# Key tops as rows and a single program ahead of the aggregation blocks, and filler rows written before the last blocks, in a graph-and-attention layer with a top-2 expert FFN

## The chip, the cores and the metric

One Trainium2 chip, one core. The metric is the device time of one launch in microseconds (us), lower is better. Three runs of the kernel before gave 1747.1 us (median), 1746.41 and 1747.79.

## The reference, cut to what matters

6250 nodes of 256 channels, 200000 edges sorted by destination, everything in float32:

```
xn = layernorm(x)
# graph branch: degree, dinv = rsqrt(in-degree + 1), h = xn @ W
gnn = prelu(segment_sum(h[src] * dinv[src] * dinv[dst], dst) + b)      # self loops included
# attention branch with linear cost, 4 heads of 32
q, k, v = split(xn @ W_qkv);  k = softmax(k, over the nodes);  q = q * 32 ** -0.5
mix = (q @ (k^T @ v per head)) @ W_out + b_out
x = x + gnn + mix
# FFN: 8 experts of 512, top 2 of each row by the gate logits of layernorm(x)
y = layernorm(x);  x = x + sum over the two picked e of w_e * (relu(y @ W1[e] + b1[e]) @ W2[e] + b2[e])
```

## The kernel before, in words

The nodes are 49 blocks of 128 rows (the last has 106). The program is a row of parts; between two of them all engines meet at a barrier.

**Part 1 (0 to 132 us)** loads x, computes the layernorm scales, counts in-degrees by matmul, and projects the first 35 blocks.

**Part 2 (132 to 212.5 us).** For each block b, ScalarE (ACT) runs `project_act` for the 14 blocks still to be projected: `scale` (L326), the copy of the transposed rows (L338) and `keep`, which copies h (L343) and keys and values (L344) out of PSUM. `project_pe` on TensorE (PE) makes these products (L363 for h, L366 for the values, L369 for the keys, which come out transposed: channels on the partitions). Then h * dinv is split in three bfloat16 parts: ACT rounds the first (`first_part`, L886), VectorE (DVE) takes the rest (L812) and casts the second (L802), GpSimd (POOL) subtracts for the third (L844). `rest_buf` is a ring of 7 blocks, so the rest of b waits for the third part of b - 7. The blocks go by sevenths: seven groups c of seven blocks. DVE also reduces the keys of a seventh to one number per partition (L807). In the same program POOL issues 21 of 49 indirect loads of edge lists (L755). At its end stands DVE's L834.

**Part 3** runs a general path if a flag says that the edges are irregular; here it is only read and skipped. DVE, PE, POOL and SP (the queue that issues DMAs) each read the flag.

**Part 4 (215.4 to 277.6 us)** makes the attention context and the node lists. Per quad of four blocks: ACT takes exp of transposed keys (L1071, the bias is the top of each channel), PE transposes them back (L1146), DVE copies (L1083), PE multiplies keys with values and keys with ones, accumulating over all blocks (L1154, L1156). Per seventh: `split_lists` on DVE (L1090, L1091, L1094 twice, L1099, L1101 twice) makes masked low and high parts of the list entries, for both halves of a pair of nodes side by side; `stack` on PE (L1165) turns them with the matrix `fold`; `keep_lists` on DVE (L1107) writes them to `lists`. POOL issues the other 28 list loads. At the end a short chain over DVE and PE makes `mix_w` (L1124 to L1138).

**Part 5, the blocks (278.2 to 1306 us).** For each block DVE makes one-hot matrices (L1327), PE multiplies them to an adjacency slab (L1434), ACT keeps it (L1291), and PE multiplies the slab with the three parts of all 49 source blocks (L1477). The first slab has to be made before the first L1477. PE starts step s with `mixed` (L1445), which needs `load_block` of block s (L1051, L1052, issued by SP). In step s DVE works on block s - 1: residual (L1338 on), normalisation, gate, and `slots`, which ends with the places of its rows in the region of each expert (L1399). POOL then scatters the rows to `x_rows` (L1279). SP stores the block (L1253) and, once that store has landed, loads block s + 1. `normal` of block b waits for the scatter of block b - 2.

**Part 6, the experts.** After the last block SP has issued the loads of w2 (L1262). DVE plans the tiles; SP then reads eight addresses, one for each expert (L1559), and writes 128 filler rows behind the rows of that expert (L1560), waits for the last scatters, stores and these fills, and loads 128 rows for each tile (L1571). PE transposes (L1707) and multiplies (L1718, L1727).

## Time and profile before

| what | us |
|---|---|
| median of three runs | 1747.1 |
| the profiled execution | 1745.28 |
| its span | 1743.7 |
| PE busy in the span | 1624.3 |
| DVE, ACT, POOL busy | 1088.7, 680.8, 402.0 |
| start of part 5 | 278.2 |
| end of the last L1477 | about 1306 |

The profile is of one execution. Its span is from the first to the last instruction, 1.6 us less than that execution took. Times below count from the start of the span. In a row, the second number is a duration; a bracket says how long the engine was idle before and what released it; xN is the number of instructions merged in the row, and where a row merges several its duration runs from the first start to the last end. PEclk is the clock that TensorE was granted, as a share of 2.4 GHz.

### The profile page before, as it was taken

The numbers are of one execution on the slowest core, as the hardware profiler recorded it, in microseconds if no ns is written. First come the engines' busy times: TensorE is split into PE (matmuls) and PEld (weight loads), VectorE is DVE, ScalarE is ACT, GpSimd is POOL, SyncE is SP. The second block draws the span as 40 slices with busy tenths as digits, with TensorE's granted clock in tenths as the row PEclk, the third lists the DMA queues.
The fourth block names the chain that finished last, engine by engine and source line by source line (L and its number), as shares of the span: only waits on it lengthen the run. The fifth ranks groups of instructions, "written<-read, shape, count | busy, mean of one in ns | idle before, by whom it ended". The sixth has DMA issues, their size and how long they took to land.

```text
span 1743.7 us, 46982 instructions
## 1 busy us (share of the span) xinstructions
PE 1624.3 (93%) x15196; PEld 1465.6 (84%) x15197; DVE 1088.7 (62%) x3021; ACT 680.8 (39%) x1687; POOL 402.0 (23%) x374
## 2 busy tenths in 40 slices
PE   5985497999999999999999999999994999999996
PEld 4875496888888888888888888888883999999996
DVE  6677677666666666666666666666643555445453
ACT  3535512433343333343333443434322444444442
POOL 3217560011111111111111111111111444444443
PEclk9997757999999999999999999999996999999998
DMA  7101014001000100000010111000005444444441
GB/s 245 52 27 38 28 30 145 26 31 33 33 33 30 36 30 30 30 30 30 30 33 33 33 32 34 30 30 30 31 28 162 71 70 69 72 68 67 72 71 27
DMA packets 81479, 88.62 MB, mean 51 GB/s; under 512 B 11413, under 2 KB 75026, under 8 KB 81286
## 3 DMA queue, kind: packets, MB, share of 16 engines
q1 hardware_dynamic: 58022, 56.25, 11.0%
q0 software_dynamic: 23408, 31.77, 9.5%
q8 instruction: 25, 0.41, 0.1%
q14 instruction: 24, 0.20, 0.0%
HBM read 47.32 MB, written 42.40 MB: 51 GB/s over the span
## 4 chain that ended last, share of the span: by engine, by line
PE 79%; DMA 2%; DVE 1%; issue 1%; SPq 1%; POOL 0%; POOLq 0%; ACT 0%; DVEq 0%
PE psum_all L1477 46%; PE psum_all L1718 10%; PE psum_all L1727 10%; PE psum_all L1434 8%; PE psum_all L1445 2%; DMA out<-kv_region 2%; PE psum_all L1707 1%; PE psum_all L1460 1%; PE psum_all L1453 1%; PE psum_all L1446 1%; DVE kv_region L1327 1%; SPq L1559 0%; SPq L1560 0%; POOL out L1587 0%; DMA x_rows<-kv_region 0%
## 5 line engine op out<-in xcount | busy, mean ns | idle before, releaser
L1477 PE MATMUL psum_all<-r_region,kv_region 128*128 128x256 bf16 x7203 | 913.9, 272 | 0.0
L1477 PEld LDWEIGHTS psum_all<-r_region,kv_region 128*128 128x128 bf16 x7203 | 662.6, 98 | 71.5 <-issue 0.2
L1291 ACT CAST kv_region<-psum_all 128x490 bf16<-128x490 f32 (+1 forms) x637 | 357.9, 563 | 620.7 <-PE psum_all L1434 620.5
L1279 POOL DMA_INDIRECT x_rows<-wk,slot_i x98 | 123.2, 1257 | 917.9 <-DVE slot_i L1399 893.9
L1327 DVE TENSOR_TENSOR kv_region<-iota_lo,lists 128x1024 bf16<-128x1024 bf16 x392 | 270.1, 689 | 17.0 <-PE psum_all L1434 7.7
L1434 PE MATMUL psum_all<-kv_region 128*128 128x98 bf16 x3136 | 250.6, 209 | 4.4 <-DVE kv_region L1327 4.1
L1434 PEld LDWEIGHTS psum_all<-kv_region 128*128 128x128 bf16 x3136 | 211.8, 98 | 20.8 <-DVE kv_region L1327 6.6
L1587 POOL DMA_INDIRECT out<-kv_region x105 | 164.7, 1569 | 251.4 <-DMA out<-kv_region 147.9
L1327 DVE TENSOR_TENSOR kv_region<-iota_key,lists 128x784 bf16<-128x784 bf16 x392 | 219.2, 559 | 0.0
L1718 PE MATMUL psum_all<-kv_region 128*128 128x128 f32 x1680 | 206.4, 276 | 0.0
L1727 PE MATMUL psum_all<-r_region,kv_region 128*128 x840 | 198.5, 379 | 0.0
L1718 PEld LDWEIGHTS psum_all<-kv_region 128*128 128x128 f32 x1680 | 197.6, 193 | 0.1
L1610 ACT ACTIVATE kv_region<-psum_all,kv_region 128x128 f32<-128x128 f32 x420 | 120.2, 369 | 138.3 <-PE psum_all L1718 138.3
L1727 PEld LDWEIGHTS psum_all<-r_region,kv_region 128*128 128x128 f32 x840 | 151.7, 190 | 16.3
L1664 DVE COPY kv_region<-g_region 128x1024 f32 x105 | 72.9, 694 | 91.7 <-issue 53.2
L1370 DVE TENSOR_TENSOR gate<-psum_all,gate_bc 128x8 f32<-128x8 f32 x49 | 8.2, 167 | 177.0 <-PE psum_all L1460 177.0
L1679 DVE TENSOR_TENSOR kv_region<-psum_all,g_region 128x256 f32<-128x256 f32 x105 | 44.6, 425 | 99.6 <-PE psum_all L1727 89.8
L1602 ACT COPY kv_region<-psum_all 128x256 f32<-128x256 f32 x105 | 39.1, 373 | 105.9 <-PE psum_all L1707 105.9
L1391 DVE TENSOR_TENSOR picked<-picked,picks 128x8 bf16<-128x8 bf16 x49 | 8.0, 163 | 97.8 <-PE psum_all L1467 97.8
L363 PE MATMUL psum_all<-io 128*128 128x256 f32 x196 | 59.0, 429 | 2.1 <-ACT io L338 2.1
L377 PE MATMUL psum_all<-ident,io 128*128 128x128 f32 x98 | 22.4, 316 | 35.8 <-ACT io L326 35.7
L1707 PE MATMUL psum_all<-ident,kv_region 128*128 128x128 f32 x210 | 40.7, 276 | 14.9 <-DMA kv_region<-x_rows 14.9
(249 smaller groups left out, 1492.4 us busy)
## 6 DMA issues: line engine op xcount, KB each, us to landing
kv_region<-x_rows SPq DMA_DIRECT2D x105, 129.0 KB, 2.2
io<-xnt SPq DMA_DIRECT2D x49, 128.0 KB, 2.1
r_region<-in_x SPq DMA_DIRECT2D x12, 512.0 KB, 4.6
io<-in_x SPq DMA_DIRECT2D x48, 128.0 KB, 2.0
out<-io SPq DMA_DIRECT2D x48, 128.0 KB, 1.7
xnt<-io POOLq DMA_DIRECT2D x34, 128.0 KB, 2.0
g_region<-in_L_ffn_W SPq DMA_DIRECT2D x8, 512.0 KB, 9.2
r_region<-in_L_ffn_W SPq DMA_DIRECT2D x8, 512.0 KB, 7.3
```

The lines of the kernel that those rows point to most:

```text
L363: pe.matmul(ps_hv[r][:, 0:D], x_t[:, k, :], wgnn_sb[:, k, :], start=(k == 0), stop=(k == KC - 1))
L1279: pool.indirect_dma_start(out=x_rows[:, :], in_=x_row[0:n, rb, c, :], in_offset=None, out_offset=bass.IndirectOffsetOnAxis(ap=slot_i[0:n, ...
L1291: act.copy(adj[:, r, :, k * BANK_COLS:k * BANK_COLS + n], ring[:, 0:BLOCKS * BANK_COLS].rearrange("p (i q) -> p i q", q=BANK_COLS)[:, :, 0 ...
L1327: last = dve.tensor_tensor(hot[:, slot, :, :, :], iota[:].unsqueeze(1).to_broadcast([P, UNIT // JN, n, JN]), mine.unsqueeze(2).to_broadcas ...
L1434: last = pe.matmul(ring[:, 0:BLOCKS * BANK_COLS].rearrange("p (i q) -> p i q", q=BANK_COLS)[:, :, 2 * n:2 * n + 2], hot_lo_u[:, slot, at / ...
L1477: last = pe.matmul(ps_am[r][:, 0:D], adj[:, r, i, :], parts[:, i, j, :], start=(i == 0 and j == 0), stop=(i == BLOCKS - 1 and j == PARTS - 1),
L1587: pool.indirect_dma_start(out=out, in_=y_out[:, q % YRING, :], in_offset=None, out_offset=bass.IndirectOffsetOnAxis(ap=x_in[:, q, D:D + 1] ...
L1610: last = act.activation(hid_t[:, r, f, :], ps_up[r][:, f * P:(f + 1) * P], ACT.Relu, bias=b1_st[:, r, f:f + 1])
L1664: dve.tensor_copy(w1_st[:, r, :, :].rearrange("p k f -> p (k f)"), w1_sb[:, bass.ds(e, 1), :, :].rearrange("p a k f -> p (a k f)"))
L1707: last = pe.transpose(ps_ft[r][:, n * P:(n + 1) * P], x_in[:, q, n * P:(n + 1) * P], ident[:])
L1718: last = pe.matmul(ps_up[r][:, f * P:(f + 1) * P], w1_st[:, r, n, f * P:(f + 1) * P], x_in_t[:, r, n, :], start=(n == 0), stop=(n == KC - 1))
L1727: last = pe.matmul(ps_dn[r][:, 0:D], hid_t[:, r, f, :], row(w2_sb[:, bass.ds(e, 1), f, :]), start=(f == 0), stop=(f == FC - 1))
```

## The change

- Keys are projected beside the values in one product per half of the channels, rows on the partitions (L366 and L369 become one line). Exp then needs the top of each channel along a row: DVE reduces keys per seventh over the blocks (`column_tops`, seven times, one number per partition and channel), then `top_of_all`; PE transposes, DVE reduces (`top_row`) and spreads, PE transposes again, and DVE subtracts it from the keys in place (`less`, per quad). ACT takes exp in place. The transposes L1146 and copies L1083 are gone.
- Parts 2 and 4 become one program ahead of part 3. The 14 projections stand in the first four sevenths. POOL issues all 49 list loads there. The second of the three parts is now a copy on ACT; the third is made by POOL for even blocks and by DVE for odd ones.
- `split_lists` works on 64 list entries instead of 128 (five instructions instead of seven); `stack` uses two matmuls of 64 rows each for every one before, and the matrix `fold` is gone.
- All exps, and all products of the context, come after the loop over the blocks.
- During block 45 of the last four, SP writes 640 filler rows for each of the eight experts, from the first free place on; the scatters of block 45 and of those after it wait for that. The eight fills of part 6, and one instruction of the plan, are gone.

```
+FILL_AT = BLOCKS - 4
+FILL_ROWS = -(-((BLOCKS - 1 - FILL_AT) * P + LAST_ROWS + P - 1) // P) * P
...
-            pe.matmul(ps_hv[r][:, D:D + P], x_t[:, k, :], wqkv_sb[:, k, 2 * HID:3 * HID],
-                      start=(k == 0), stop=(k == KC - 1))
-        for k in range(KC):
-            last = pe.matmul(ps_hv[r][:, D + P:D + 2 * P], wqkv_sb[:, k, HID:2 * HID],
-                             x_t[:, k, :], start=(k == 0), stop=(k == KC - 1))
+            last = pe.matmul(ps_hv[r][:, D:2 * D], x_t[:, k, :], wqkv_sb[:, k, HID:3 * HID],
+                             start=(k == 0), stop=(k == KC - 1))
...
+PROJECT = [4, 4, 3, 3, 0, 0, 0]
+FIRST_OF = [SPLIT + sum(PROJECT[:c]) for c in range(7)]
+TOP_AT = 4
+quads_of = {5: range(0, 6), 6: range(6, QUADS + 1)}
...
+        def rest(b):
+            n = b % SEVENTH
+            dve.wait_ge(s_hi, b + 1)
+            if b % 2 == 1:
+                wait(dve, s_low_even, (b - SEVENTH) // 2 + 1)
+            dve.scalar_tensor_tensor(out=rest_buf[:, n, :], in0=x_all[:, b, :], scalar=dinv[:, b:b + 1],
+                                     in1=parts[:, b, 0, :], op0=ALU.mult, op1=ALU.subtract
+                                     ).then_inc(s_rest, 1)
+
+        def low_odd(b):
+            dve.wait_ge(s_mid, b + 1)
+            dve.tensor_tensor(parts[:, b, 2, :], rest_buf[:, b % SEVENTH, :], parts[:, b, 1, :], ALU.subtract)
+
+        def column_tops(c):
+            to = (c + 1) * SEVENTH if c < 6 else BLOCKS - 1
+            dve.wait_ge(s_kept, to)
+            dve.tensor_reduce(top7[:, c, :], kv_all[:, c * SEVENTH:to, 0, :].rearrange("p b n -> p n b"),
+                              AX_X, ALU.max).then_inc(s_top, 1)
+
+        def top_of_all():
+            dve.wait_ge(s_kept, BLOCKS)
+            dve.wait_ge(s_top, 7)
+            dve.tensor_tensor(top7[0:LAST_ROWS, 6, :], top7[0:LAST_ROWS, 6, :],
+                              kv_all[0:LAST_ROWS, BLOCKS - 1, 0, :], ALU.max).then_inc(s_top, 1)
+            dve.wait_ge(s_top, 8)
+            dve.tensor_reduce(top, top7.rearrange("p c n -> p n c"), AX_X, ALU.max).then_inc(s_top, 1)
+
+        def top_row():
+            dve.wait_ge(s_toprow, 1)
+            dve.tensor_reduce(kmax[:], ps_top[:, 0:P], AX_X, ALU.max).then_inc(s_top, 1)
+            dve.wait_ge(s_top, 10)
+            dve.tensor_copy(top_bc, kmax[:].to_broadcast([P, P])).then_inc(s_top, 1)
+
+        def less(n):
+            m, those = quad_rows(n)
+            dve.wait_ge(s_toprow, 2)
+            keys = kv_all[0:m, those, 0, :]
+            dve.tensor_tensor(keys, keys, ps_top[0:m, P:2 * P].unsqueeze(1).to_broadcast(
+                [m, keys.shape[1], P]), ALU.subtract).then_inc(s_less, 1)
...
+        def split_lists(c):
+            mine = slice(c * SEVENTH, (c + 1) * SEVENTH)
+            dve.wait_ge(s_list[c], 16 * SEVENTH)
+            wait(dve, s_stack, c)
+            dve.tensor_scalar(lo_i, ell[:, mine, :], P - 1, None, ALU.bitwise_and).then_inc(s_z, 1)
+            dve.tensor_scalar(hi_i, ell[:, mine, :], 6, -2, ALU.arith_shift_right,
+                              ALU.bitwise_and).then_inc(s_z, 1)
+            dve.tensor_tensor(inside, iota_k[:].unsqueeze(1).to_broadcast([P, SEVENTH, SLOTS]),
+                              deg_m[:, mine].unsqueeze(2).to_broadcast([P, SEVENTH, SLOTS]),
+                              ALU.is_lt).then_inc(s_z, 1)
+            dve.wait_ge(s_z, Z_OPS * c + 3)
+            dve.tensor_tensor(z_lists[:, 0, :, :], lo_i, inside, ALU.mult).then_inc(s_z, 1)
+            dve.scalar_tensor_tensor(out=z_lists[:, 1, :, :], in0=hi_i, scalar=half_k[:, 0:1], in1=inside,
+                                     op0=ALU.add, op1=ALU.mult).then_inc(s_z, 1)
+
...
+        dve.wait_ge(s_bound, 3)
+        for c in range(7):
+            for n in range(SEVENTH):
+                b = c * SEVENTH + n
+                rest(b)
+                if b % 2 == 0 and b > 0:
+                    low_odd(b - 1)
+                if c == 5 and n == 1:
+                    top_row()
+                if c in quads_of and n == 3:
+                    for q in quads_of[c]:
+                        less(q)
+            if c > 0:
+                column_tops(c - 1) if c < TOP_AT else None
+            if c == TOP_AT:
+                for d in range(TOP_AT - 1, 7):
+                    column_tops(d)
+                top_of_all()
+            if c >= 3:
+                keep_lists(c - 3)
+            if c >= 2:
+                split_lists(c - 2)
+        keep_lists(4)
+        split_lists(5)
+        dve.memset(ctx_m, 0.0).then_inc(s_cchain, 1)
+        keep_lists(5)
+        split_lists(6)
+        dve.wait_ge(s_ctx, QUADS + 1)
...
+        def low_even(b):
             pool.wait_ge(s_mid, b + 1)
-            pool.tensor_tensor(row(parts[:, bass.ds(b, 1), 2, :]), rest_buf[:, n, :],
-                               row(parts[:, bass.ds(b, 1), 1, :]), ALU.subtract).then_inc(s_low, 1)
-
-        pool.wait_ge(s_bound, 4)
+            pool.tensor_tensor(parts[:, b, 2, :], rest_buf[:, b % SEVENTH, :], parts[:, b, 1, :],
+                               ALU.subtract).then_inc(s_low_even, 1)
+
+        pool.wait_ge(s_bound, 2)
         passed(pool)
-        for b in range(EARLY_LISTS):
-            low_part(b, b % SEVENTH)
+        for b in range(BLOCKS):
             gather_lists(pool, b)
-        for b in range(EARLY_LISTS, BLOCKS):
-            low_part(b, b % SEVENTH)
+            if b % 2 == 0:
+                low_even(b)
...
+            wait(act, s_rest, b if b >= 6 * SEVENTH else b - 1)
+            act.activation(parts[:, b, 0, :], x_all[:, b, :], ACT.Copy, scale=dinv[:, b:b + 1]
+                           ).then_inc(s_hi, 1)
+
+        def second_part(b):
+            act.wait_ge(s_rest, b + 1)
+            act.copy(parts[:, b, 1, :], rest_buf[:, b % SEVENTH, :]).then_inc(s_mid, 1)
+
+        for c in range(7):
+            for n in range(SEVENTH):
+                if n < PROJECT[c]:
+                    b = FIRST_OF[c] + n
+                    body(b, b % 2, (b - 1) % 4)
+                    if b == BLOCKS - 1:
+                        turned(b, 0, b % 4)
+                        keep(b - 1, 1)
+                        keep(b, 0)
+                b = c * SEVENTH + n
+                first_part(b)
+                if b > 0:
+                    second_part(b - 1)
+        second_part(BLOCKS - 1)
+        for q in range(QUADS + 1):
+            m, those = quad_rows(q)
+            act.wait_ge(s_less, q + 1)
+            keys = kv_all[0:m, those, 0, :]
+            act.activation(keys, keys, ACT.Exp).then_inc(s_exp, 1)
...
+        def stack(c):
+            pe.wait_ge(s_z, Z_OPS * (c + 1))
+            wait(pe, s_listed, c)
+            for j in range(2):
+                for n in range(SEVENTH):
+                    for h in range(2):
+                        at = slice(h * NODE_PAIRS, (h + 1) * NODE_PAIRS)
+                        last = pe.matmul(ps_stack[j][at, n * NODE_PAIRS:(n + 1) * NODE_PAIRS],
+                                         z_lists[at, j, n, :], ident_b[at, at], start=True, stop=True)
+            last.then_inc(s_stack, 1)
+
+        def context(n):
+            m, those = quad_rows(n)
+            pe.wait_ge(s_exp, n + 1)
+            for b in range(BLOCKS)[those]:
+                pe.matmul(ps_c[:, 0:P], kv_all[0:m, b, 0, :], kv_all[0:m, b, 1, :],
+                          start=(b == 0), stop=(b == BLOCKS - 1), skip_group_check=True)
+                last = pe.matmul(ps_sum[:, 0:1], kv_all[0:m, b, 0, :], ones[0:m, 0:1],
+                                 start=(b == 0), stop=(b == BLOCKS - 1), skip_group_check=True)
+            last.then_inc(s_ctx, 1)
+
+        for c in range(7):
+            for n in range(PROJECT[c]):
+                b = FIRST_OF[c] + n
+                body(b, b % 2, (b - 1) % 4)
+            if c == 3:
+                products(BLOCKS - 1, 0, (BLOCKS - 1) % 4)
+                pe.wait_ge(s_xt, BLOCKS)
+                for k in range(KC):
+                    last = pe.transpose(ps_b[:, k * P:(k + 1) * P], wqkv_sb[:, k, 0:HID], ident[:])
+                last.then_inc(s_c, 1)
+            if c == TOP_AT:
+                pe.wait_ge(s_top, 9)
+                pe.transpose(ps_top[:, 0:P], top, ident[:]).then_inc(s_toprow, 1)
+            if c == 5:
+                pe.wait_ge(s_top, 11)
+                pe.transpose(ps_top[:, P:2 * P], top_bc, ident[:]).then_inc(s_toprow, 1)
+            if c >= 2:
+                stack(c - 2)
+        for q in range(QUADS + 1):
+            context(q)
+            if q == 3:
+                stack(5)
+        stack(6)
...
+        if isinstance(b, int) and b == FILL_AT:
+            sp.wait_ge(s_fillat, 1)
+            for e in range(EXPERTS):
+                to = sp.value_load(fill_i[0:1, e:e + 1], min_val=0, max_val=EXPERTS * REGION - FILL_ROWS)
+                sp.dma_start(x_rows[bass.ds(to, FILL_ROWS), :].rearrange("(a p) n -> p a n", p=P),
+                             filler.unsqueeze(1).to_broadcast([P, FILL_ROWS // P, ROW])
+                             ).then_inc(s_filled, 16)
...
+        if isinstance(b, int) and b == FILL_AT:
+            pool.wait_ge(s_filled, EXPERTS * 16)
...
+        if isinstance(b, int) and b == FILL_AT:
+            dve.tensor_copy(fill_i[:], place[0:1, 2, :]).then_inc(s_fillat, 1)
...
-    sp.wait_ge(s_plan, 1)
-    for n in range(EXPERTS):
-        to = sp.value_load(per_i[0:1, 2, n:n + 1], min_val=0, max_val=EXPERTS * REGION - P)
-        sp.dma_start(x_rows[bass.ds(to, P), :], filled).then_inc(s_filled, 16)
...
-    sp.wait_ge(s_filled, EXPERTS * 16)
...
-    link(dve.tensor_tensor(per_i[:, 2, :], counted, expert_base[:], ALU.add))
```

## Rows read from the trace of the kernel before

**Rows 1.** Chain of waits, its first piece in part 5: start us, us, what.

```profile
278.20 8.74 DVE kv_region L1327 x16
```

**Rows 2.** Windows: stretch, length, busy of PE, PEld, DVE, ACT, POOL; PEclk, DMA share, GB/s.

```profile
137.20:212.50 75.30, 42.48 (x206) 36.55 (x204) 57.20 (x111) 41.31 (x105) 55.42 (x70) 0.82 0.12 35
215.40:252.80 37.40, 34.82 (x208) 34.40 (x208) 24.38 (x43) 8.66 (x12) 28.49 (x28) 0.50 0.16 39
252.80:277.60 24.80, 16.93 (x147) 14.38 (x145) 21.08 (x44) 1.56 (x3) 0.44 (x1) 0.84 0.01 2
1311.00:1321.00 10.00, 2.23 (x10) 1.38 (x10) 5.50 (x29) 0.37 (x1) 3.12 (x2) 0.50 1.09 359
```

**Rows 3.** Groups by line, 128 to 330 us: busy us, mean ns | idle before.

```profile
L755 POOL DMA_INDIRECT g_region<-src_pad,ptr_i x49 | 49.5, 1010 | 15.9 <-issue 11.5 <-POOLq L948 4.3
L844 POOL TENSOR_TENSOR r_region<-g_region,r_region 128x256 bf16<-128x256 f32 x49 | 34.9, 719 | 20.5 <-DVE r_region L802 20.1
L802 DVE CAST r_region<-g_region 128x256 f32 (+1 forms) x49 | 27.7, 577 | 0.0
L812 DVE SCALAR_TENSOR_TENSOR g_region<-r_region,dinv 128x256 f32 (+1 forms) x49 | 26.5, 550 | 17.9 <-POOL r_region L844 9.3 <-ACT r_region L886 8.3
L886 ACT ACTIVATE r_region<-r_region,dinv (+1 forms) x49 | 24.3, 511 | 27.8 <-DVE g_region L812 18.8 <-issue 8.1
L1107 DVE CAST lists<-psum_all 128x448 bf16<-128x448 f32 x14 | 8.0, 614 | 0.0
L807 DVE TENSOR_REDUCE kmax<-kv_region x6 | 6.5, 1076 | 0.0
L1090 DVE TENSOR_SCALAR g_region<-g_region 128x448 int32<-128x448 int32 x7 | 2.9, 417 | 0.0
```

**Rows 4.** Timeline, one projected block in part 2: start us, us, instruction.

```profile
143.20 0.60 ACT L326 ACTIVATE io<-r_region,g_region 128x256 f32 x1
144.12 1.11 PE L363 MATMUL psum_all<-io 128*128 128x256 f32 x4
144.48 0.53 ACT L886 ACTIVATE r_region<-r_region,dinv  x1
```

**Rows 5.** Timeline, two rests of the last seventh.

```profile
204.00 0.48 DVE L812 SCALAR_TENSOR_TENSOR g_region<-r_region,dinv 128x256 f32 x1 [1.01 <-POOL r_region L844]
205.46 0.48 DVE L812 SCALAR_TENSOR_TENSOR g_region<-r_region,dinv 128x256 f32 x1 [0.78 <-POOL r_region L844]
```

**Rows 6.** Timeline, context products of two blocks that follow each other.

```profile
225.79 0.77 PE L1154 MATMUL psum_all<-kv_region,g_region 128*128 128x128 f32 x2
226.65 0.78 PE L1154 MATMUL psum_all<-kv_region,g_region 128*128 128x128 f32 x2
```

**Rows 7.** Timeline, the end of part 2, start of part 4, and end of part 4.

```profile
212.26 0.22 DVE L834 COPY g_region<-g_region 128x49 int32<-128x49 int32 x1
215.42 0.35 SPq L1051 DMA_DIRECT2D io<-in_x  x1
270.92 0.10 DVE L1124 RECIPROCAL flag<-psum_all 128x1 f32<-128x1 f32 x1
276.86 0.69 DVE L1138 COPY mix_w<-psum_all 128x512 f32<-128x512 f32 x1 [2.17 <-PE psum_all L1190]
```

**Rows 8.** Steps 46 to 48: slots of block 45 (timeline), start of step 48 (chain).

```profile
1265.26 0.17 DVE L1399 TENSOR_REDUCE slot_i<-place 128x2 int32<-128x16 f32 x1
...
1288.20 0.87 PE psum_all L1445 x4
```

**Rows 9.** Page, DMA issues: out<-in, queue, count, KB each, median us to landing.

```profile
io<-xnt SPq DMA_DIRECT2D x49, 128.0 KB, 2.1
```

**Rows 10.** Part 6: L1279's scatter of 1318.14, last fill (chain), first tile (timeline).

```profile
DMA to landing us min/median/max: 8.8/8.8/8.8
...
1328.46 2.55 DMA x_rows<-kv_region
...
1334.03 0.69 PE L1707 MATMUL psum_all<-ident,kv_region 128*128 128x128 f32 x2 [14.53 <-DMA kv_region<-x_rows]
```

360 lines of the change are left out of this document (95 added, 265 removed).

## The prediction

> **What bounds the kernel now.** I read the chain of waits first. From 278.2 us to 1306 it is PE in the block steps, and this change leaves their PE, DVE and ACT work alone. So whatever part 5's start moves, the end moves by the same amount. Its first piece is DVE's one-hot work at 278.20 [rows 1], which starts when the last copy of part 4 and a barrier are done. The windows by stage come next [rows 2]. In part 2 no engine is full: of 75.3 us DVE is busy 57.2, POOL 55.4, PE 42.5, ACT 41.3. The groups by line say why [rows 3]: they wait in a ring. DVE's L812 waits on ACT and POOL, ACT's L886 on DVE, POOL's L844 on DVE. In part 4 up to 252.8 PE is busy 34.8 of 37.4 us at a granted clock of 0.50: there PE is the bound, at half speed. After that, at mostly full clock, DVE with 21.1 of 24.8 is the fuller one. At the other end, after the last block, PE waits 14.53 us for the first tile, whose load stands behind the eight fills [rows 10].
>
> **The loop of the new program, sevenths 0 to 3.** They hold all 14 projections. ACT spends 1.28 us on the copies of a projected block (143.20 to 144.48) [rows 4], then L886 at 0.51 and the new copy of the second part. No row has that copy; it lies between the mean of the four operations in rows 4 (1.28 / 4 = 0.32) and L886's 0.51; I take 0.3, as three of those four are copies of this size. PE needs two products like the one of 1.11 us for each block [rows 4], and 0.13 that stays visible of the transposes: 2.35 us, a little above ACT's 2.1. (The merged key and value product streams as many columns as the two it replaces: I cost that edit at 0, between a gain of 0.5 us per block, should the weight loads it saves have been seen, and 0.) So 14 x 2.35 = 32.9. The other 14 blocks take L886 and the copy, 0.81: 11.4. The last projection drains in line, two more rounds less what overlaps: 3.3. Together 47.6, and from 137.2 that ends at 184.8. The bounds are 40 us (PE never in the way: 14 x 2.1 + 11.4) and 60 us (PE granted a clock of 0.82 on average as in part 2, so 36% of the products twice as long, 14 x 0.36 x 2.35 = 12 more).
>
> POOL has 49 list loads of 1.01 and 25 subtractions of 0.72 [rows 3], 67.5 us, and up to 0.3 between them (15.9 us idle before 49): about 79, so it could be done at 216. It is no bound if the loop ends later. DVE loses the cast (27.7 us) and half of its waits on POOL.
>
> **Sevenths 4 to 6.** Here DVE is the bound, as lists, tops and subtractions now stand between the rests in its queue, and ACT and POOL wait behind them. Its prices: rest 0.55 (L812); an odd third part, no row, between 0.3 and 0.72 (POOL's price), taken as 0.45; a column top reduces 896 numbers as L807 does in 1.08, but to 128 results, which can cost nothing or half as much again; I take 1.3; `less` on 512 columns, from L1107's 0.61 for 448, 0.65; `keep_lists` two L1107, 1.2; `split_lists` five instructions, two like L1090 at 0.4 and three like L1107 but overlapping, 2.4 (bound above 5 x 0.61 = 3.1) [rows 3]. In order:
> - behind seventh 3: top 1.3, keep 1.2, split 2.4: 4.9
> - seventh 4: seven rests with half as many third parts and the hand-overs to ACT at 0.9: 6.3; four tops 5.2; the top of all 1.5; keep and split 3.6: 16.6
> - seventh 5: 6.3, `top_row` 0.6, six `less` 3.9, keep and split 3.6: 14.4
> - seventh 6: ACT waits for the rest of the block before, so each block takes a full round, 1.46 us (205.46 less 204.00) [rows 5]: 10.2; the other `less` 3.9: 14.1
>
> The sum is 50.0, with bounds 44 and 57: the last rest ends at 234.8; before, L834 at 212.26 closed the whole part [rows 7]. That is the cost of queueing list work in front of rests; it buys that four of seven lists are done by then.
>
> **The context.** PE has `stack(4)` in front of it, and that waits for `split_lists(4)`, which DVE does after seventh 6: 3.6, and 28 matmuls of 64 columns: at 1.2 GHz these stream 0.053 each, 1.5 (between 0.7 at full clock and 3, twice that price). ACT's first exp takes 0.72 (8.66 us for 12) [rows 2] and is ready in this time. So the context begins at 239.9. It has 49 blocks, and one block takes 0.86 us at the granted clock of 0.50 (226.65 less 225.79) [rows 6]: 42.1. `stack(5)` adds 1.5: 283.5. Before, PE was through with it ahead of the reciprocal at 270.92 [rows 7], and had made the transposes as well. These are saved, but everything else that DVE and ACT did in parallel is now ahead of PE and no longer beside it.
>
> The clock is the hinge. In rows 2 it stayed at 0.50, which is 1.2 GHz, from 215.4 to 252.8 with PE busy 34.8 of 37.4 us; ahead of that PE had been busy 42.5 of 75.3. The new context meets PE after sevenths 4 to 6, where it has little to do, and it has only the products, without the transposes. So I price it at the low clock.
> The Trainium skill, "TensorE: Matmul & The Clock Gate", section "What's actually happening", has it that the low rate is the default and that sustained matmul activity releases it. By that rule the context would run at full rate soon after it starts and take about half as long, some 20 us less than my sum. This trace disagrees for this very instruction mix, for 34.8 busy us on end; it is the first rival below.
>
> **Tail and barriers.** From the reciprocal at 270.92 to the end of the last copy (276.86 + 0.69) are 6.6 us [rows 7]: mix_w is ready at 290.1. Part 3, with its read of the flag, now stands between this and part 5. From the end of L834 (212.48) to SP's first issue at 215.42 are 2.9 us [rows 7]. Part 5 starts at 293.0 instead of 278.2: 14.8 later.
>
> **The fills.** SP gets the eight addresses at 1265.3 [rows 8]. 8 x 640 rows of 1032 bytes are 5.28 MB; at the 359 GB/s of rows 2 that is 14.7 us, at the pace of SP perhaps 19 (SP's issue for 128 rows grows with the rows). So they are done between 1280 and 1284.5. Behind them in SP's queue stand the store of block 46 and, after its landing, the load of block 48, 2.1 us each [rows 9]: 1284.5 to 1289. PE wants that block at 1288.20 [rows 8]. I take 0.5 us, between 0 and 11 (transfer at half that rate). POOL's scatters of 45 and 46 come after the fills and before DVE wants their buffers in step 48, so they cost nothing; cover gone, they would cost the same lateness.
> What it returns: before, the last fill, issued at 1328.46 with 2.55 to land, gives 1331.0, and PE starts at 1334.03, 3.0 later [rows 10]. Now the last scatter decides. It landed 8.8 us after 1318.1, at 1326.9, under the traffic of w2 and of the fills; without the latter (1.06 MB, 2.9 us at that rate) 1324, and PE at 1327, and a little sooner still if the ring is freer: 7.5 us gained, between 4.1 (1326.9 stays) and 10 (it lands as fast as an undisturbed transfer).
>
> **The sum.** +14.8 + 0.5 - 7.5 = +7.8 us. On the profiled execution's 1745.28 this gives 1753.1; the median of the runs is 1.8 above that execution, so 1754.9. Own range of this case: loop 40 to 60 and 44 to 57, fills 0 to 11, return 4.1 to 10; not all ends meet: -5 to +20. Changes under 0.2% (3.5 us) can't be told from none here.
>
> **Rivals.**
> - **The clock rises in the context (not slower).** Place: the 49 context blocks. If PE is granted full clock from their start, 21 us less: 1734. If it rises at `stack(5)`, which is denser than the products and comes after 16 blocks, the 33 others save 0.43 each, 14 us: 1741. It decides as soon as 10 blocks run at full clock. For it: at 252.8 the clock did rise in the midst of this work (mean 0.84 behind it) [rows 2]. Against it: the 34 busy us before that, and fewer columns per weight load now. The skill's rule above is this rival. Chance 0.22.
> - **The loop is shorter than my sum.** ACT runs ahead while DVE does list work, and tops and splits take their lower prices: 40 + 44 instead of 47.6 + 50, 13 to 14 us less: 1741; halfway 1748. For it: in part 2 DVE's average prices hold waits on POOL that go. Against it: the strict rounds of seventh 6, and PE's clock in the early sevenths. Chance 0.21.
> - **The fills collide.** The transfer is slower than 359 GB/s or SP's issue takes 2.5 us each; the load of block 48 is late, PE waits up to 11 us in step 48, and the scatters push against step 48 as well: 1756 to 1765. For it: SP's queue is in order, and the slack is under 4 us. Chance 0.12.
> - The fills are the only part that must do what they say: that PE starts its first tile earlier I doubt least.
>
> **How the numbers follow.** Forecast 0.45, of which slower 0.40 and same 0.05. Clock: faster 0.20, same 0.02. Short loop: faster 0.10, same 0.09, slower 0.02. Collision: slower 0.08, same 0.02, faster 0.02. In all faster 0.32, same 0.18, slower 0.50. The range holds the clock rival but for its full case, and on the upper side the long loop: 1735 to 1768.
>
> **What would show it.** Right: PEclk 0.50 from about 240 to 283 with PE full on the two context lines, part 5 starting near 293, last rest near 235, first tile 20 us (less 7.5) nearer to the last block's end. Wrong: a clock of 1.00 in the context; DVE idle in sevenths 4 to 6, which makes ACT or POOL the bound; a start of part 5 before 280; PE idle at the start of step 48.

## The result and the profile after

The changed kernel takes 1765.9 us (median of 4, 1764.75 to 1766.77) against 1746.8 (4, 1746.41 to 1747.79): ratio 1.0108, 95% interval 1.0091 to 1.0126, 19 us slower. A second set of runs of both, on another occasion, gave 1765.0 against 1747.3, ratio 1.0101 (1.0085 to 1.0118). The forecast was 1754.9, so the direction was right and the size was not: +19.1 where +7.8 was summed. The time lies inside the stated range (1735 to 1768), near its upper end. One of four executions of e3 below took 2157.8 us in the slower state and is left out; all others here are fast ones, compared with fast ones.

The profiled spans are 1764.4 (after) and 1743.7 (before). Windows of the kernel after: stretch, length, busy of PE, PEld, DVE, ACT, POOL; PEclk, DMA share, GB/s.

```profile
140.30:185.00 44.70, 31.55 (x157) 24.47 (x155) 24.42 (x42) 32.41 (x94) 30.95 (x34) 0.84 0.18 53
185.00:239.70 54.70, 7.97 (x106) 6.21 (x106) 46.21 (x82) 22.29 (x60) 33.48 (x38) 0.57 0.11 29
239.70:245.30 5.60, 0.93 (x29) 0.86 (x29) 4.58 (x8) 5.57 (x10) 2.26 (x3) 0.50 0.05 12
245.30:288.10 42.80, 42.80 (x226) 42.72 (x224) 7.17 (x15) 2.67 (x6) 0.00 (x0) 0.50 0.00 1
288.10:299.10 11.00, 4.76 (x36) 2.69 (x36) 4.05 (x11) 0.00 (x0) 0.02 (x1) 0.50 0.01 3
```

The second and the fourth row answer to [rows 2]. From 185 to 240 DVE works 46 of 55 us, with lists, tops and subtractions between the rests, and PE stands nearly idle. Then PE runs the context alone, full for 42.8 us at a clock of 0.50, while DVE does 7. What the kernel before did side by side (PE 34.8 and DVE 24.4 of the same 37.4 us) stands here one behind the other.

The groups by line of the kernel after, 140 to 300 us, which answer to [rows 3] (busy us, mean ns | idle before):

```profile
L767 POOL DMA_INDIRECT g_region<-src_pad,ptr_i x49 | 48.3, 985 | 15.8 <-issue 10.3 <-DVE deg_m L804 4.7
L1028 PE MATMUL psum_all<-kv_region 128*128 128x128 f32 (+1 forms) x98 | 38.0, 491 | 0.0
L817 DVE SCALAR_TENSOR_TENSOR g_region<-r_region,dinv 128x256 f32<-128x256 f32 x49 | 28.0, 580 | 28.2 <-ACT r_region L964 28.2
L969 ACT CAST r_region<-g_region 128x256 bf16<-128x256 f32 x49 | 19.6, 400 | 22.6 <-DVE g_region L817 22.6
L828 DVE TENSOR_REDUCE g_region<-kv_region 128x128 f32<-128x896 f32 (+1 forms) x7 | 11.2, 1631 | 0.0
L1020 PE MATMUL psum_all<-ident_b,g_region 64*64 64x64 bf16 x196 | 6.7, 239 | 46.7 <-DVE g_region L864 46.7
```

DVE's wait on POOL's third part (9.3 us in rows 3) is gone; in its place the rests wait 28.2 us for ACT, whose first part stands behind the projections. PE waits 46.7 us for the split lists (L864): 8.9 ahead of 178.41, in the midst of the projections, and 37.8 from 189 on, in sevenths 4 to 6 and at the start of the context. A column top costs 1.63 us. (x98 are the 49 products of keys with values: each leaves two records.)

The chain of waits of the kernel after, at the start of part 5, at the fills (L1233) with the load behind them, and at the first tile (start us, us, what):

```profile
299.12 8.73 DVE kv_region L1307 x16
...
1299.37 0.37 SPq L1233
...
1299.79 7.42 DMA out<-io
1307.27 0.33 SPq L762
...
1307.64 4.44 DMA io<-xnt
...
1312.12 2.07 PE psum_all L1427 x4
...
1342.02 1.57 POOL x_rows L1259
...
1343.89 7.50 DMA x_rows<-wk,slot_i
...
1353.91 2.12 DMA kv_region<-x_rows
1356.07 0.69 PE psum_all L1682 x2
```

Part 5 starts at 299.12 instead of 278.20 [rows 1]. The eight fills keep SP from 1286.95 to 1299.75; behind them the store of block 46 takes 7.42 us to land and the load of block 48 4.44, where [rows 9] has 2.1 for that load, so step 48 starts at 1312.12 instead of 1309. In [rows 8] no stall stood there: against the start of part 5 it is at 1013.0 now and was at 1010.0. At the end the last scatter's landing, and no longer the last fill [rows 10], is what the first tile waits for. The chain runs over the load of a second tile, at 1356.07; the first tile's products start at 1354.81:

```profile
1354.81 0.69 PE L1682 MATMUL psum_all<-ident,kv_region 128*128 128x128 f32 x2 [9.56 <-DMA kv_region<-x_rows]
```

All stage marks (us) of this study's traces in one table: the first rest (start of the rests, end of part 1), the start of the last copy of the context (mix_w), the start of the first and of the last of PE's products with mix_w (steps 0 and 48), and what lies between the start of the last product with the adjacency and the end of the span.

| kernel | first rest | last copy | step 0 | step 48 | to the end |
|---|---|---|---|---|---|
| before | 137.2 | 276.9 | 287.7 | 1288.7 | 437.9 |
| before, again | 139.9 | 279.0 | 289.9 | 1290.8 | 437.7 |
| after | 140.3 | 294.2 | 308.6 | 1313.6 | 432.8 |
| after, again | 139.3 | 293.2 | 307.5 | 1312.2 | 432.9 |
| e1 after without the early fills | 140.4 | 294.4 | 308.8 | 1309.9 | 438.3 |
| e2 before with the early fills | 137.2 | 276.2 | 287.1 | 1292.4 | 433.7 |
| e3 two products | 137.6 | 291.0 | 305.2 | 1310.7 | 435.1 |
| e4 surplus products | 139.1 | 271.6 | 285.9 | 1291.2 | 433.8 |
| e13 fewer of them | 140.6 | 294.5 | 309.1 | 1314.1 | 433.9 |
| e5 before, surplus products | 140.1 | 283.1 | 293.9 | 1294.9 | 437.9 |
| e12 before, more of them | 140.7 | 278.8 | 289.7 | 1291.3 | 437.8 |
| e6 before, fills one block later | 140.0 | 279.0 | 289.8 | 1290.7 | 434.4 |
| e8 context beside the loop | 138.4 | 282.9 | 297.2 | 1302.2 | 433.2 |
| e9 and surplus products | 140.3 | 264.5 | 279.1 | 1283.0 | 433.1 |
| e10 and fills later | 140.4 | 264.5 | 278.8 | 1279.3 | 434.0 |
| e11 surplus products at more places | 140.4 | 264.7 | 279.7 | 1279.1 | 435.3 |
| f1 w2 later | 139.0 | 262.8 | 277.4 | 1277.6 | 444.4 |
| f2 no part 3 | 138.2 | 262.2 | 272.7 | 1273.3 | 433.7 |

### The profile page after: what moved, and what is told of

The parts are those of the page before. It is cut to its first block, busy times and chain, and to the rows that moved or that the text cites. A ratio compares the mean times of both kernels' runs of the same rounds, so it can differ in the third digit from the quotient of the medians.

```text
span 1764.4 us, 46225 instructions
## 1 busy us (share of the span) xinstructions
PE 1621.5 (92%) x15051; PEld 1450.9 (82%) x15052; DVE 1072.2 (61%) x2979; ACT 691.4 (39%) x1736; POOL 383.7 (22%) x349
## 4 chain that ended last, share of the span: by engine, by line
PE 76%; DMA 4%; DVE 1%; SPq 1%; issue 1%; POOL 0%; POOLq 0%; ACT 0%; DVEq 0%
PE psum_all L1459 44%; PE psum_all L1693 9%; PE psum_all L1702 9%; PE psum_all L1416 8%; DMA out<-kv_region 3%; PE psum_all L1427 2%; PE psum_all L1682 1%; PE psum_all L1442 1%; PE psum_all L1435 1%; PE psum_all L1428 1%; DVE kv_region L1307 0%; DMA x_rows<-wk,slot_i 0%; DMA out<-io 0%; SPq L1232 0%; DMA io<-xnt 0%
## 5 line engine op out<-in xcount | busy, mean ns | idle before, releaser
L1307 DVE TENSOR_TENSOR kv_region<-iota_lo,lists 128x1024 bf16<-128x1024 bf16 x392 | 269.9, 688 | 20.9 <-PE psum_all L1416 7.6
L1586 ACT ACTIVATE kv_region<-psum_all,kv_region 128x128 f32<-128x128 f32 x420 | 119.8, 368 | 138.4 <-PE psum_all L1693 138.4
L1427 PE MATMUL psum_all<-mix_w,io 128*128 128x256 f32 x196 | 52.5, 392 | 3.0 <-DMA io<-xnt 3.0
L364 PE MATMUL psum_all<-wk,io 128*128 128x256 f32 x196 | 53.1, 395 | 0.0
```

What stands on the lines that cost most here:

```text
L1307: last = dve.tensor_tensor(hot[:, slot, :, :, :], iota[:].unsqueeze(1).to_broadcast([P, UNIT // JN, n, JN]), mine.unsqueeze(2).to_broadcas ...
L1427: pe.matmul(ps_am[r][:, D:2 * D], xt_ld[:, r, k, :], mix_w[:, k, :], start=(k == 0), stop=False)
L1586: last = act.activation(hid_t[:, r, f, :], ps_up[r][:, f * P:(f + 1) * P], ACT.Relu, bias=b1_st[:, r, f:f + 1])
```

## The experiments

Theory after the result: (A) the program ahead of the blocks costs because its context waits for DVE's queue and then runs alone at the low clock; (B) the early fills cost nearly what they give, as a load stands behind them; (C) part 1 ended 3.1 us later because of the merged product. Main rivals: PE's clock is decided by what PE did before and not by this f32 work; the fills help and the loss is all A's; part 1 varies by itself.

### The two halves apart: e1 and e2

e1 takes the filler edit out of the changed kernel, e2 puts it alone into the kernel before:

```diff
-                if isinstance(b, int) and b == FILL_AT:
-                    sp.wait_ge(s_fillat, 1)
-                    for e in range(EXPERTS):
...
+            for n in range(EXPERTS):
+                to = sp.value_load(per_i[0:1, 2, n:n + 1], min_val=0, max_val=EXPERTS * REGION - P)
+                sp.dma_start(x_rows[bass.ds(to, P), :], filled).then_inc(s_filled, 16)
```

> The changed kernel with the filler edit undone: eight fills of 128 rows behind the last block as in the kernel before, the program ahead of the blocks as changed. Theory (the program ahead costs 20.9 us up to the start of part 5, and the early fills cost 4.85 us in step 48 and give back 3.75 us): the time falls by about 1 us against the changed kernel, to 1763 to 1766, a ratio of 1.009 to 1.011 to the kernel before; part 5 starts near 299, step 48 starts 1010 us behind it and takes 17.9 us, and 28 us lie between the last block and the first tile. Rival (the early fills are worth what the forecast said, 7 us, and the program ahead costs less): 1772.

> The kernel before with the filler edit alone: 640 rows of every region written in block 45's step, nothing else changed. Theory: the fills hold back the store of block 46 and the load of block 48, so step 48 starts some 3 us late and takes nearly 2 us longer, and the wait for the first tile shortens by 3.7 us: +1 us, ratio 0.9995 to 1.002. The forecast's accounting (+0.5 and -7.5) says 7 us faster, ratio 0.996. Rival (the collision came only with this run's timing): 3.7 us faster, ratio 0.998.

e1: 1766.8, ratio 1.0102 (1.0082 to 1.0122). e2: 1748.7, ratio 0.9999 (0.9989 to 1.0009). So the whole loss is the program ahead's, and the fills are worth nothing. The traces say why it is nothing and not 7 us: between step 0 and step 48 lie 1001.1 us in e1 and 1005.3 in e2 (1001.0 before), and from the last product to the end 438.3 and 433.7. Step 48 itself takes longer too, as its first products show (2.07 us below, 0.86 without a stall). From step 0 to the last product with the adjacency (the span less the last column, less step 0) the early fills cost 4.8 us in the changed kernel (1023.0 against 1018.2 in e1) and 6.6 in e2 (1024.7 against 1018.1 before); at the end they give back 5.5 and 4.2. In e2's chain, the last fill, the store behind it, the load, and the late products:

```profile
1277.28 0.37 SPq L1267
1277.70 8.14 DMA out<-io
1285.90 0.33 SPq L1056
1286.29 4.60 DMA io<-xnt
1290.94 2.07 PE psum_all L1461 x4
```

### One block later: e6

```diff
-FILL_AT = BLOCKS - 4
+FILL_AT = BLOCKS - 3
```

> The kernel before with the filler edit moved one block later: 512 rows of every region, written in block 46's step, so that the load of block 48 is issued ahead of them. Theory (the edit's cost is the fills standing ahead of that load in SP's queue): step 48 starts 1001 us behind step 0 as in the kernel before, the return of about 4 us stays, so 1742 to 1745, ratio 0.9965 to 0.999. Rival (what costs is the traffic of the fills itself, wherever it stands): within 1 us of the kernel before, and step 48 or the first tile is late by 4 us again.

1743.7, ratio 0.9972 (0.9961 to 0.9983): 4.8 us faster than the kernel before, which took 1748.6 on that occasion; 3.5 of it is the shorter end. With the later place 512 rows for each expert are enough, where it was 640. Step 48 is 1000.9 us behind step 0, so the stall is gone, and the end stays short (434.4). In its chain step 48 follows the products of step 47 directly, and the same four products take 0.86 us instead of 2.07:

```profile
1287.62 2.64 PE psum_all L1493 x24
1290.26 0.86 PE psum_all L1461 x4
```

The idea of the early fills was sound; its place, ahead of a load that the next step waits for in the same queue, cost what it gave.

### The clock of the context: e4 and e13

e4 puts 77 surplus bf16 products into PE's idle time ahead of the context; e13 keeps only the first 49.

```diff
+                def warm(n):
+                    for _ in range(n):
+                        pe.matmul(ps_mix[:, 0:2 * P], ident_b[:], iota_lo.rearrange("p q j -> p (q j)"),
+                                  start=True, stop=True)
...
+                    if c == 6:
+                        for b in range(6 * SEVENTH, BLOCKS):
+                            pe.wait_ge(s_rest, b + 1)
+                            warm(7)
+                        warm(24)
                     if c >= 2:
                         stack(c - 2)
+                warm(4)
```

> The changed kernel with idle PE filled by 77 surplus bf16 products of 256 columns (written to a bank that is overwritten later): 7 behind each rest of the seventh 6, 24 ahead of the fifth stack of lists, 4 behind it. They change no result. If the clock of the context is only a matter of what PE did before it (rival of the forecast), it now reads 1.00, the context takes 21 to 30 us instead of 42.8, part 5 starts 12 to 21 us earlier, and the time is 1745 to 1754. If the f32 work of the context itself keeps the clock low, the context stays within 3 us of 42.8, and the time within 3 us of 1766 (up to 1769 if the surplus products delay the fifth stack).

> The changed kernel with only the 49 surplus products behind the rests of the last seventh; the 24 ahead of the fifth stack and the 4 behind it are left out, so PE has about 6 us of near idleness between them and the context. If the clock holds over that gap, the context takes 22 us again and the time is that of the run with all 77, 1745 to 1747. If it falls in the gap, the context's f32 products don't bring it back, and the time is 1763 to 1768.

e4: 1745.5, ratio 0.9983 (0.9972 to 0.9994), 20.5 us faster than the changed kernel by work that computes nothing; from the first rest to step 0 it takes 146.8 us instead of 168.3. e13: 1765.0, ratio 1.0094. The windows of e4:

```profile
240.00:244.00 4.00, 2.91 (x50) 2.44 (x49) 3.24 (x6) 4.00 (x9) 0.40 (x1) 1.00 0.04 8
```

and of e13 in the same stretches:

```profile
236.00:240.00 4.00, 1.88 (x14) 1.21 (x14) 3.06 (x8) 1.60 (x4) 2.27 (x4) 1.00 0.07 16
240.00:244.00 4.00, 0.94 (x7) 0.60 (x7) 3.97 (x8) 3.96 (x7) 2.26 (x3) 1.00 0.07 16
244.00:246.00 2.00, 1.32 (x30) 1.26 (x31) 0.95 (x3) 2.00 (x5) 0.00 (x0) 0.50 0.00 0
250.00:260.00 10.00, 10.00 (x70) 9.98 (x72) 0.00 (x0) 0.00 (x0) 0.00 (x0) 0.50 0.01 2
```

Both traces have PE at 1.00 (2.4 GHz) at 240. In e4 PE then works 2.91 of 4 us and the clock stays; in e13 it works 0.94 and the clock is at 0.50 two microseconds later. From then on the 98 records of the context's products with the values have a median of 276 ns in e4 and 491 ns in e13, as in the changed kernel, and neither trace changes its clock within them: e13 is full for 42 us and stays at 0.50, e4 is full for 22 and stays at 1.00. So it is not this f32 work that holds the clock down. What PE had before it decides, and in these traces this work only keeps it. That does not hold for all f32 products: in the changed kernel the projections ran with PEclk 0.76 from 140 to 150 and 1.00 from 150 to 170. And in the kernel before the clock rose amid the context's products, at 253 [rows 2], where transposes and stacks stood between them; what raised it there no run separates.

### The clock in the kernel before: e5 and e12

e5 adds 42 such products behind the last six rests of part 2 and 12 ahead of part 4, e12 also 6 ahead of every quad of part 4.

> The kernel before with 54 surplus bf16 products of 256 columns on idle PE: 7 behind each of the last six rests of part 2 and 12 ahead of the first transposes of part 4; no result changes. If PE's clock in part 4 depends on what PE did just before, it reads 1.00 from 215 us on in place of 0.50, and PE's 34 busy us up to 252 fall to about 17. Then DVE (24 busy us in the same stretch) and POOL's 28 list loads (28 us) are next, so the gain is only 3 to 10 us: 1738 to 1744. If the transposes themselves keep the clock low, part 4 stays at 62.8 us and the time within 2 us of 1747.

> The kernel before with surplus products as in the earlier trial (7 behind each of the last six rests, 12 ahead of part 4), and 6 more ahead of each quad's transposes in part 4. There the clock was 1.00 at the start of part 4 and fell to 0.50 at about 224, in a stretch in which PE was busy 9.2 of 14 us. If gaps in PE's work let it fall, filling them keeps it at 1.00; part 4 is then set by DVE and POOL (28 list loads from 215 on, about 30 us, then the last lists and the tail of 6.6), 215 to about 262, part 5 starts 10 to 16 us earlier: 1732 to 1740. If the transposes themselves lower it, the surplus products cost double price, 13 x 1.3 us, part of it in gaps: 1750 to 1765.

e5: 1749.9, ratio 1.0010 (1.0001 to 1.0019). e12: 1746.7, ratio 0.9989 (0.9980 to 0.9999). Two windows of e5, and then two of e12:

```profile
216.00:230.00 14.00, 9.16 (x68) 8.27 (x69) 8.03 (x15) 4.68 (x6) 9.03 (x9) 0.85 0.22 59
252.00:265.00 13.00, 13.00 (x85) 13.00 (x85) 7.71 (x14) 1.83 (x3) 2.70 (x3) 0.50 0.04 10
```

```profile
230.00:240.00 10.00, 8.81 (x93) 8.56 (x92) 8.80 (x18) 1.98 (x4) 7.72 (x8) 1.00 0.11 26
252.00:265.00 13.00, 11.60 (x117) 11.22 (x115) 10.75 (x19) 1.83 (x3) 3.95 (x4) 1.00 0.06 14
```

In e5 the clock fell in the gaps of part 4's start and then, unlike in [rows 2], did not rise at 252: part 4 got 4 us longer. In e12 it was mostly at 1.00, and still from the last rest to the last copy 65.9 us passed, against 67.2 in both traces of the kernel before. Both expectations missed. DVE is busy 8.8 of 10 us there. That the low clock was worth nothing in this part does not follow: from 215 to 271 us the sums of PE's own lines fell from 65.9 to 48.5 us, but the surplus products put 14.6 in their place, and DVE still waited 15.0 us for PE's transposes (16.5 before). Which engine bounds this part at the full clock stays open.

### The context beside the loop: e8, e9 and e10

```diff
-        quads_of = {5: range(0, 6), 6: range(6, QUADS + 1)}
+        quads_of = {5: range(0, QUADS + 1)}
+        EXP_BY = [0] * 39 + [2, 4, 6] + list(range(7, 14))
...
                         if b > 0:
                             second_part(b - 1)
+                        for q in range(EXP_BY[max(b - 1, 0)], EXP_BY[b]):
+                            exp(q)
...
+                    if c == 6:
+                        for q in range(6):
+                            context(q)
                     if c >= 2:
                         stack(c - 2)
```

> The changed kernel with the context beside the loop: all subtractions of the column tops in the seventh 5, the exponentials between the parts of blocks 39 to 48 on ACT, and six quads of the context on PE ahead of the fifth stack. No surplus products. Theory (the program ahead is late because the context stands behind DVE's lists): the context starts near 226 in place of 245; at the low clock its 42.8 us end near 270 in place of 288, part 5 starts 15 to 19 us earlier, and the time is 1747 to 1752. Rival (the exponentials in ACT's queue lengthen every round of the last seventh, and DVE's lists wait for PE's stacks behind the context): less than 8 us gained, 1758 or more.

> The same as the run before (context beside the loop), with 42 surplus bf16 products of 256 columns on idle PE: 7 behind each rest of blocks 38 to 41 and 14 ahead of the context. If what PE did before sets the clock, the context of 42.8 us shrinks to about 22 and ends before DVE's last lists, so DVE sets the end of the part near 258, part 5 starts near 264 instead of 299, and the time is 1728 to 1736. If the clock falls back because the quads of the context come with gaps, as ACT lets them through, the context reads 0.50 and the time is that of the run before.

> The context beside the loop with its 42 surplus products, as run before, and the fills one block later (512 rows in block 46's step). If the two gains are independent (the moved fills took 4.3 us off the step's delay and kept the return), the time falls by 4 to 5 us against that run: 1731 to 1734. If step 48 was only late because the fills met another transfer, nothing changes: 1736 to 1738.

e8: 1756.2, ratio 1.0049 (1.0034 to 1.0064). It gains 9.7 us, less than expected: the context starts at 233.0 and not at 226, as the fourth stack stands in front of it and comes after a seventh 5 that now holds all subtractions. e9: 1736.9, ratio 0.9940 (0.9925 to 0.9954), just above what was expected; its context runs at 1.00 from 236.5 to 259.9. e10: 1731.9, ratio 0.9905 (0.9888 to 0.9921), the fastest complete kernel together with e11: 34 us below the changed kernel and 16 below the one before. The gains of clock and of fills add up.

### More surplus products: e11

> The run before with surplus products at two more places where PE idles ahead of work that it bounds: 16 at the start of part 5 and 2 behind each of the first ten builds of a bank; and 20 behind the plan's transposes and 12 behind the last scatter's landing, ahead of the first tile. There, in the traces so far, PE runs its first 3 to 5 us at 0.50. If the clock follows what PE did just before, each place gives 1 to 2.5 us: 1727 to 1731. Rival: the surplus products stand in front of work that waits for PE, and cost what they give: within 1 us of the run before, or above it.

1731.3, ratio 0.9901 (0.9885 to 0.9918), within the interval of e10. At the start of part 5 the products themselves ran at the low clock and pushed step 0 from 278.8 to 279.7; behind the plan they did not hold the clock up to the first tile:

```profile
270.00:274.00 4.00, 4.00 (x27) 2.96 (x25) 3.86 (x8) 0.53 (x1) 0.00 (x0) 0.50 0.69 219
...
1318.00:1324.00 6.00, 4.88 (x22) 3.76 (x21) 0.00 (x0) 0.75 (x2) 0.00 (x0) 0.50 0.41 111
```

### The last scatter, the gap at part 5, and part 1: f1 to f4, and e3

f1 issues w2's loads behind those of the first two tiles, f2 leaves part 3 out (the general path, which does nothing for these inputs); both start from e10. f3 and f4 are the kernels before and after once more. e3 is the changed kernel with the merged product split again:

```diff
-                    last = pe.matmul(ps_hv[r][:, D:2 * D], x_t[:, k, :], wqkv_sb[:, k, HID:3 * HID],
+                    pe.matmul(ps_hv[r][:, D + P:2 * D], x_t[:, k, :], wqkv_sb[:, k, 2 * HID:3 * HID],
...
+                    last = pe.matmul(ps_hv[r][:, D:D + P], x_t[:, k, :], wqkv_sb[:, k, HID:2 * HID],
```

> The fastest kernel so far (context beside the loop with surplus products, fills in block 46's step), with w2's eight loads issued behind the loads of the first two tiles instead of ahead of the last scatter. If the last scatter lands late (8.3 us in that kernel) because w2's traffic goes ahead of it, it now lands in 2 to 3 us and the first tile starts 4 to 6 us earlier; the first product with w2 then waits for w2, whose issue takes 10 us, so the time moves by less than 2 us from 1731.9 either way. If the landing is that of the scatter itself, it stays above 7 us and the time grows by 5 to 9 us, as w2 comes late.

> The same fastest kernel with part 3 left out altogether (the general path for inputs that don't pass the flag's test; for these inputs it does nothing but read the flag). If the flag's read and its barrier make the gap between the last copy of the program and part 5, the gap falls from 4.2 us to about 0.7, and the time by 3.5 us, to 1727.5 to 1729.5. If the gap is another's (POOL's or SP's work ahead of part 5), it stays and the time within 1 us of 1731.9.

> The kernel before, unchanged, profiled once more. If the end of part 1 varies from execution to execution, its first rest comes anywhere between 137.2 and 140.7, and the span changes by as much; if it is fixed, at 137.2 as in the profile shown.

> The changed kernel, unchanged, profiled and timed once more. Time 1764 to 1767, ratio 1.009 to 1.011. If the end of part 1 varies from execution to execution, its first rest comes between 137.2 and 140.7; if the merged product sets it, at 140.3 again.

> The changed kernel with the keys and the values projected by two products of 128 columns, both with the rows stationary, in place of one of 256. Theory (the merged product lowers PE's busy share, its clock is granted later in part 1, and this is the 3.1 us): the first rest comes at about 137.2 instead of 140.3, the granted clock between 10 and 50 us reads as in the kernel before, and the time is 3 us below the changed kernel, 1762 to 1764. Rival (the clock of part 1 has another cause, such as a different start): part 1 stays at 140.3 or goes later, the time within 1 us of the changed kernel.

f1: 1741.3, ratio 0.9967 (0.9954 to 0.9979), 9 us slower than e10. The last scatter still lands after 6.66 us, with no load of w2 in flight, and then PE waits for w2. From f1's chain:

```profile
1306.79 6.66 DMA x_rows<-wk,slot_i
...
1322.54 8.83 DMA r_region<-in_L_ffn_W
...
1331.83 0.66 PE psum_all L1700 x2
```

The suspicion that w2's traffic is what delays the scatter falls: 6.66 of the 8.31 us of e10 remain without it, and in all other traces this landing takes 7.5 to 9.1 us.

f2: 1728.5, ratio 0.9892 (0.9876 to 0.9909), 3.4 us below e10. From the last copy (262.2, 0.69 long) to the first one-hot work at 263.24 lie 0.3 us; in the changed kernel it is 4.2. The gap is part 3 with its reading of the flag, as expected. From f2's chain:

```profile
263.24 8.73 DVE kv_region L1242 x16
```

f3, f4 and e3: the unchanged kernel before, profiled again, has its first rest at 139.9, against 137.2 in the profile shown; the view of its line:

```profile
L812 DVE SCALAR_TENSOR_TENSOR g_region<-r_region,dinv x49: 467/484/987, 139.9 to 211.9; 128x256 f32 x42, 128x256 f32<-128x256 f32 x7
```

In six traces with the unchanged part 1 it comes at 137.2, 137.2, 139.9, 140.0, 140.1 and 140.7, in eleven with the merged product at 138.2 to 140.6, and in e3 at 137.6. So the 3.1 us of the first comparison can't be put down to the change: one and the same kernel shows nearly the whole range. e3's time, 1766.2 (median of three; ratio 1.0091, 1.0065 to 1.0116), shows no gain clear of the noise either. Between f3 and f4, whose part 1 ends within 0.6 us, step 0 differs by 17.6 us and the spans by 17.5.

## Why the prediction was wrong

Counted from the first rest, step 0 comes at 150.5 and 150.0 in the two traces of before and at 168.3 and 168.2 in those of after: the program ahead costs 18.0 us where 14.8 was summed. By the forecast's own steps, with the kernel after:

- **Sevenths 0 to 3.** Summed 47.6; the last rest of the seventh 3 is at 193.05 and ends at 193.5, so 53.2. Missed was work that already stands in these sevenths: a split of lists behind the seventh 2, and tops behind the sevenths 1 and 2. DVE was away from 173.6 to 178.3 with a top and a split. PE has `stack(0)` in its queue ahead of the projections of seventh 3 and waited for that split, ACT waited for PE, and DVE then waited 4.51 and 5.17 us for ACT. The low clock took its share as well: three products at the start and two at 179.78 took 1.46 to 1.91 us, where the others took 1.03 to 1.12, some 3.5 us in all. The sum had them at full clock, its upper bound of 60 did not. How the 5.6 us divide between the two no run shows. Timelines of the kernel after, first DVE, then PE and ACT:

```profile
173.60 1.67 DVE L828 TENSOR_REDUCE g_region<-kv_region 128x128 f32<-128x896 f32 x1
...
178.28 1.35 DVE L817 SCALAR_TENSOR_TENSOR g_region<-r_region,dinv 128x256 f32<-128x256 f32 x1
184.15 0.48 DVE L817 SCALAR_TENSOR_TENSOR g_region<-r_region,dinv 128x256 f32<-128x256 f32 x1 [4.51 <-ACT r_region L964]
...
190.14 0.48 DVE L817 SCALAR_TENSOR_TENSOR g_region<-r_region,dinv 128x256 f32<-128x256 f32 x1 [5.17 <-ACT r_region L964]
```

```profile
178.41 0.96 PE L1020 MATMUL psum_all<-ident_b,g_region 64*64 64x64 bf16 x28 [8.93 <-DVE g_region L864]
...
179.78 1.91 PE L361 MATMUL psum_all<-io 128*128 128x256 f32 x4
...
180.02 0.37 ACT L336 COPY io<-psum_all 128x256 f32<-128x256 f32 x1 [5.03 <-PE psum_all L372]
```

- **Sevenths 4 to 6.** Summed 50.0, took 46.2 (193.5 to 239.7), though a top cost 1.63 and not 1.3: the rests behind list work go in quick succession, as ACT has run ahead meanwhile, 0.6 to 0.9 us each in the seventh 4 and 1.1 in the seventh 6, not 0.9 and 1.46. The two errors nearly cancel: 99.4 against 97.6.
- **To the context, the context, the tail.** 5.6 us (5.1 summed), 42.8 at the low clock (43.6) and 6.8 (6.6): right in size. The low clock was priced right for an incomplete reason. The forecast took it from this instruction mix having stayed at 0.50 before; e4 ran the same mix at 1.00. The Trainium skill, "TensorE: Matmul & The Clock Gate", section "What's actually happening", says that activity releases the low rate. For the bf16 products of e4 (0.58 on the mean of 228 to 232 us, 1.00 behind) the trace agrees; for the context's f32 products, full for 42.8 us at 0.50, it does not. The first rival was thus decided ahead of its place, by PE's idleness in sevenths 4 to 6, which the forecast had named.
- **The barrier.** 2.9 summed, 4.2 found. f2 shows that it is part 3: its read of the flag, its jump and its barrier, which no run takes apart.
- **The fills' cost.** Summed 0.5 and bounded at 11; step 48 came 3.0 us late and then took 19.73 instead of 17.88, as the clock fell in the stall. 4.85 in all, 4.35 more than summed. The mis-sized term is what stands behind the fills: 2.1 us each were taken for the store and the load, and they took 7.42 and 4.44. The store was in flight while the last fills landed, 4.7 to 7.5 us each behind their issue, the last at 1306.9. The load was issued at 1307.64, when they had landed; beside it ran the scatters of blocks 45 and 46, which had waited for the fills, four issues from 1307.79 to 1311.58. The forecast had these at no cost; that they slowed the load is read from the overlap and was not tested alone. The fills left SP sooner than thought: the last at 1299.75, 13.5 us after it had begun to read the first address, where 15 to 19 were taken; but the transfer ran at 317 GB/s from 1290 to 1303, where 359 was taken. The rival "the fills collide" is what happened, in addition to the likeliest case and not instead of it. Timeline, the first of these scatters:

```profile
1307.79 0.96 POOL L1259 DMA_INDIRECT x_rows<-wk,slot_i  x1 [38.51 <-DVE slot_i L1381]
```

- **The return.** 7.5 summed, 5.0 found: from the last product's end to the first tile 28.0 us before and 23.0 after (1331.83 to 1354.81); 4.5 in the second pair of traces. That is inside the forecast's bounds of 4.1 and 10. (The 3.7 and 3.75 that stand in expectations were counted up to the second tile's products at 1356.07.) Measured from the last block's end the last scatter landed only 1.3 us sooner than before (19.6 us behind it instead of 20.9), not 2.9, as its landing is mostly its own (f1); 3.4 us, not 3.0, lie between that landing and the first tile.

So three terms failed, all in one direction: the program ahead by 3.0 us (17.8 in the first pair of traces), the fills' cost by 4.35 and the return by 2.5. The forecast's +7.8 and these 9.9 make +17.7; counted from the first rest, the spans differ by 17.6 and 18.1 us in the two pairs. The medians differ by 17.8 in the second set of runs and by 19.1 in the first; the 1.3 us between the two sets no step explains. What the forecast said of the kernel before, that in its part 4 PE is the bound at half speed, e12 neither confirms nor refutes.

## What to carry to other kernels

Ahead of a long stretch that PE bounds, look at what PE does just before it: here idleness there cost 20 us of a 43 us stretch, and cheap surplus products in the idle time gave them back. A transfer that can be issued early belongs behind, not ahead of, the load that the next step waits for in the same queue, and moving it by one block turned no gain into 3 to 7 us (the interval of e6). Work moved out of a parallel stage into the queue of another engine must be charged with what now stands behind it, and every list of such insertions counted from its first turn.

## What was not expected of the hardware

- The clock keeps its level through f32 products at either: 42.8 us full at 0.50 and 22 us full at 1.00, the same 98 records at a median of 491 and 276 ns.
- The same kernel ended part 1 at 137.2 and at 139.9 in two executions, and its granted clock from 40 to 50 us was 0.83 and 0.66. A difference of 3 us at one mark of two single traces is therefore no finding.
- Behind eight fills of 645 KB the store of a block took 7.4 (after) and 8.1 us (e2) to land, against 1.7 in the median of the kernel before; the load behind it, beside the scatters that the fills had held back, took 4.4 and 4.6, against 2.1. A scatter of 106 rows took 6.7 us to land with nothing of w2 in flight.
